# Convolution bands over four slots, and the mean products in the up product's banks

### What is the reference?

```python
x = x + _L0_conv_ref(_gn(x), ...)      # group norm with 32 groups of 3 channels
...
s0, s1, s2 = jnp.split(x, 3, axis=1)   # 32 channels each
s1 = _dwconv(s1 + s0, dw_w0, dw_b0)    # 3x3 depthwise
s2 = _dwconv(s2 + s1, dw_w1, dw_b1)
x = jnp.concatenate([s0, s1, s2], axis=1)
y = _ln(x_flat, ln1_g, ln1_b)          # over the channels: needs their mean
```

### What was edited?

A band takes four slots in place of three: the taps go over them as 3, 2, 2, 2, with slots of their own for GpSimd's additions, and the convolution starts seven slots earlier (FIRST_CONV 47 in place of 40). The statistics for the group norm keep three slots a band. The two mean products write to banks 0 and 1 of the up product's PSUM (hid_ps) in place of sm_ps; they stand behind the second variance in TensorE's program, and ScalarE's copy of them at the end of its slot. The group step's product moves behind the second variance too, one slot earlier, with its copy further down in VectorE's slot. The ring u has two buffers in place of three.

```diff
-    SXR, XBR, S0R, UR, CR, MR = 3, 2, 4, 3, 2, 2
+    SXR, XBR, S0R, UR, CR, MR = 3, 2, 4, 2, 2, 2
...
-    FIRST_CONV = 40
+    FIRST_CONV = 47
...
         def band_at(s, off):
             b, j = divmod(s + FIRST_CONV - off, BT)
-            return (TILES * b + j // 3, j % 3) if 0 <= b < BLOCKS and j < 3 * TILES else (None, None)
+            return (TILES * b + j // 4, j % 4) if 0 <= b < BLOCKS else (None, None)
+        def stats_at(s):
+            b, j = divmod(s + FIRST_CONV - STATS, BT)
+            return (TILES * b + j // 3, j % 3) if 0 <= b < BLOCKS and j < 3 * TILES else (None, None)
...
-        NORM, XSUM, CONV1, CSUM = -6, -5, 6, 10
+        NORM, XSUM, CONV1, CSUM = -6, -5, 7, 12
...
@@ GpSimd
                         tt(xb[:, n % XBR, 1, :], xb[:, n % XBR, 0, :], xb[:, n % XBR, 1, :], ALU.add).then_inc(xsum, 1)
+                    if p == 3:
                         pool.wait_ge(normed[2], n + 1)
...
-                    n, p = band_at(s, 3)
+                    n, p = band_at(s, 4)
...
-                    if p == 1:
+                    if p == 2:
                         wait_n(pool, m_pe[1], n - UR + 1)
                         tt(u[:, n % UR, :], s0[:, n % S0R, :], cv[0][:, n % CR, :], ALU.add).then_inc(usum, 1)
...
@@ ScalarE: from before the norm to behind the second square of the second variance
-                    for k, off, step in ((0, XSUM, 2), (1, CSUM, 0)):
...
-                            ac(mrow[k][:, n % MR, :], sm_ps[0:IB, 0:T], ACT.Identity).then_inc(m_act[k], 1)
...
+                    for k, off, step in ((0, XSUM, 3), (1, CSUM, 0)):
...
+                            ac(mrow[k][:, n % MR, :], hid_ps[0:IB, k, 0:T], ACT.Identity).then_inc(m_act[k], 1)
...
@@ VectorE
-                def tap_of(k, s, off, kw):
+                TAPS = (((0, 1, 2), (3, 4, None), (5, 6, None), (7, 8, None)),
+                        ((0, 1, 2), (None, 3, 4), (None, 5, 6), (None, 7, 8)))
+                def tap_of(k, s, off, place):
...
@@ TensorE, the up product
                         wait(pe, h_ok, t)
+                        rows_read(s - 1)
                         for m in range(HB):
...
@@ TensorE, the mean products: from before the third spread of roots to here
-                        mm(sm_ps[0:IB, 0:T], const("image_mean"), xb[:, n % XBR, 2, :], start=True, stop=True).then_inc(m_pe[0], 1)
...
-                        rows_read(s)
+                        group_read(s - 1)
...
                         variance(hi2[:, :], lo2[:, :]).then_inc(n2_var, 1)
+                    n, p = band_at(s, XSUM)
+                    if p == 3:
+                        wait_n(pe, m_act[0], n)
+                        pe.wait_ge(xsum, 2 * n + 2)
+                        mm(hid_ps[0:IB, 0, 0:T], const("image_mean"), xb[:, n % XBR, 2, :], start=True, stop=True).then_inc(m_pe[0], 1)
+                    n, p = band_at(s, CSUM)
+                    if p == 0:
+                        wait_n(pe, m_act[1], n)
+                        pe.wait_ge(csum, n + 1)
+                        mm(hid_ps[0:IB, 1, 0:T], const("image_mean"), u[:, n % UR, :], start=True, stop=True).then_inc(m_pe[1], 1)
```

More of the change, by code:

```diff
@@ L737, in _ @@
                 for s in SLOTS:
-                    n, p = band_at(s - 1, STATS)
+                    n, p = stats_at(s - 1)
                     if n is not None and n >= TILES and 3 * n + p + SXR < 3 * BANDS:
@@ L747, in _ @@
                     n, p = band_at(s - 1, XSUM)
-                    if p == 2:
+                    if p == 3:
                         sp.wait_ge(m_act[0], n + 1)
@@ L920, in _ @@
                         ac(hi3[:, :], x3_t(all_ch, t), ACT.Square, scale=C ** -0.5).then_inc(n3_hi, 1)
+                    for k, off, step in ((0, XSUM, 3), (1, CSUM, 0)):
+                        n, p = band_at(s, off)
+                        if p == step:
+                            act.wait_ge(m_pe[k], n + 1)
+                            if n >= MR:
+                                act.wait_ge(m_st[k], 16 * (n - MR + 1))
+                            ac(mrow[k][:, n % MR, :], hid_ps[0:IB, k, 0:T], ACT.Identity).then_inc(m_act[k], 1)
             @block.vector
@@ L996, in chains @@
                             b_step(i, name)
-                def tap_of(k, s, off, kw):
-                    n, kh = band_at(s, off)
-                    if n is None or (k == 1 and n < TILES):
+                TAPS = (((0, 1, 2), (3, 4, None), (5, 6, None), (7, 8, None)),
+                        ((0, 1, 2), (None, 3, 4), (None, 5, 6), (None, 7, 8)))
+                def tap_of(k, s, off, place):
+                    n, p = band_at(s, off)
+                    if n is None or TAPS[k][p][place] is None or (k == 1 and n < TILES):
                         return
-                    t = n % TILES
+                    t, at_ = n % TILES, TAPS[k][p][place]
+                    kh, kw = divmod(at_, 3)
                     ready = (in0, in1)[k]
[L1005 to L1012, removed]
+                    if at_ == 0:
+                        if n >= CR:
+                            dve.wait_ge(cv_st[k], 64 * (n - CR + 1))
+                            dve.wait_ge((usum, csum)[k], n - CR + 1)
+                        dve.wait_ge(ready, n + 1)
+                    if at_ == 6 and t < TILES - 1:
+                        dve.wait_ge(ready, n + 2)
                     o, src = as_rows(cv[k][:, n % CR, :]), rows(pad[k], t, kh, kw)
-                    at_ = 3 * kh + kw
                     wait_n(dve, tap[k], 9 * n + at_)
@@ L1020, in tap_of, with pair_of_taps @@
                     ins.then_inc(tap[k], 1)
-                def pair_of_taps(s, kw):
-                    tap_of(0, s, 0, kw)
-                    tap_of(1, s, CONV1, kw)
+                def pair_of_taps(s, place):
+                    tap_of(0, s, 0, place)
+                    tap_of(1, s, CONV1, place)
                 def group_step(b, name):
@@ L1090, in _ @@
                     chains(s, 2, b=("proj",))
[L1091 to L1094, removed]
                     if has(s + LT):
@@ L1110, in _ @@
                         tt(y3_t(CM, t), x3_t(all_ch, t), x_ps[0:CM, 0:T], ALU.mult).then_inc(n3_y, 1)
-                    n, p = band_at(s, STATS)
+                    n, p = stats_at(s)
                     if n is not None and n >= TILES:
@@ L1117, in _ @@
                         nc.vector.bn_stats(stats[:, p, n % TILES, :], sx[:, k % SXR, :]).then_inc(st_ok, 1)
+                    for off, names in ((GROUPS, ("aggr", "sq", "moment")), (GROUPS + 1, ("gsq", "gvar", "var")), (GROUPS + 2, ("shift",))):
+                        b = block_at(s, off)
+                        if b is not None:
+                            for name in names:
+                                group_step(b, name)
                     if chain_e(s, 0) is not None and chain_b(s, 0) is not None:
@@ L1131, in _ @@
                         ts(var2[:, :], sm_ps[0:CH, VAR:VAR + NCH], 0.0, EPS_CONV, ALU.max, ALU.add).then_inc(n2_cp, 1)
+                    b = block_at(s, GROUPS)
+                    if b is not None:
+                        group_step(b, "copy")
                     chains(s, 1, b=("keyed",))
@@ L1142, in _ @@
                         stt(x3_t(all_ch, t), x_ps[0:CM, 0:T], proj1_b[:, 0:1], x3_t(all_ch, t), ALU.add, ALU.add).then_inc(f_x4, 1)
[L1143 to L1149, removed]
                     pair_of_taps(s + 1, 0)
@@ L1197, in e_link, with group_read @@
                     last.then_inc(e_pe, 1)
[L1199 to L1205, removed]
                 def rows_read(s):
-                    wait_n(pe, m_act[0], xsum_done(s))
+                    wait_n(pe, m_act[0], sum(1 for q in range(SLOTS[0], s + 1) if band_at(q, XSUM)[1] == 3))
                     wait_n(pe, m_act[1], sum(1 for q in range(SLOTS[0], s + 1) if band_at(q, CSUM)[1] == 0))
+                def group_read(s):
+                    b = block_at(s, GROUPS)
+                    if b is not None:
+                        pe.wait_ge(g_dve, at(b, G_DVE, "copy"))
                 def links(s, off, b=None, e=None):
@@ L1260, in _ @@
                         wait(pe, n2_cp, s)
-                        rows_read(s - 1)
+                        group_read(s - 1)
                     links(s, 1, b="gw", e="proj")
@@ L1377, in _ @@
                         variance(hi2[:, :], lo2[:, :]).then_inc(n2_var, 1)
+                    n, p = band_at(s, XSUM)
+                    if p == 3:
+                        wait_n(pe, m_act[0], n)
[6 more added lines that the diff above has]
+                        mm(hid_ps[0:IB, 1, 0:T], const("image_mean"), u[:, n % UR, :], start=True, stop=True).then_inc(m_pe[1], 1)
+                    b = block_at(s, GROUPS)
+                    if b is not None:
+                        wait(pe, n3_cp, s - 1)
+                        wait(pe, n2_cp, s + 1)
+                        links_read(s, 3, b="mix")
+                        links_read(s, 1, b="raw", e="mix")
```

(8 more changed lines are left out.)

### What does the profiler show before the change?

One profiled execution on the slowest core, in us unless ns is written; L12 is line 12 of the kernel. 1 busy time (PEld: TensorE's weight loads), 2 busy tenths in 40 slices (PEclk: granted clock), 3 DMA queues, 4 the chain that ended last, 5 costly groups with the idle time before them and its releaser, 6 DMA issues. The chain is left out here.

```text
span 2391.9 us, 38668 instructions
## 1 busy us (share of the span) xinstructions
PE 2100.5 (88%) x11874; PEld 1360.4 (57%) x11874; DVE 1698.1 (71%) x3131; ACT 1315.5 (55%) x1713; POOL 1476.8 (62%) x1187
## 2 busy tenths in 40 slices
PE   3276488999998999999999999998779999999984
PEld 2133355666665666666666666665457666666642
DVE  4575877677888767888765665554335779999988
ACT  0212245666655666656666666656312777776784
POOL 1344466767875768877655555544244778897952
PEclk9987599999999999999999999999855999999998
DMA  5555521133331222321211111111021112333335
GB/s 122 124 143 134 125 61 44 42 95 103 84 94 44 61 71 68 83 56 53 56 49 45 45 45 45 33 30 30 26 76 41 33 36 79 101 101 95 96 94 178
DMA packets 119522, 175.99 MB, mean 74 GB/s; under 512 B 25621, under 2 KB 118682, under 8 KB 118938
## 3 DMA queue, kind: packets, MB, share of 16 engines
q1 hardware_dynamic: 119322, 173.53, 27.0%
HBM read 116.24 MB, written 57.19 MB: 73 GB/s over the span
## 5 line engine op out<-in xcount | busy, mean ns | idle before, releaser
L1019 DVE SCALAR_TENSOR_TENSOR cv<-pad,taps,cv 128x448 f32<-128x448 f32 x392 | 306.3, 808 | 2.2
L1270 PE MATMUL hid_ps<-mid_y,up 98*128 98x448 f32 x672 | 287.2, 564 | 21.4 <-DVE mid_y L1062 19.1
L797 POOL TENSOR_TENSOR root<-var,consts 112x4 f32<-112x4 f32 x112 | 137.4, 1227 | 230.0 <-DVE var L1081 229.9
L1369 PE MATMUL yz_ps<-h,down 128*97 128x448 f32 x672 | 271.9, 540 | 0.0
L801 POOL TENSOR_TENSOR lo<-sq,hi 97x448 bf16<-97x448 f32 x112 | 115.7, 1033 | 170.5 <-ACT hi L879 170.5
L1160 PEld LDWEIGHTS x_ps<-consts,root 112*97 112x97 f32 x1344 | 167.0, 166 | 87.6 <-issue 61.6
L1601 DVE TENSOR_REDUCE g_top<-g_pre_ps 128x1 f32<-128x1344 f32 x105 | 163.5, 1557 | 66.5 <-PE g_pre_ps L1629 66.5
L868 ACT ACTIVATE h<-hid_ps 128x1344 f32<-128x1344 f32 x112 | 144.7, 1292 | 118.5 <-PE hid_ps L1270 117.8
L918 ACT ACTIVATE sq<-x 97x448 f32<-97x448 f32 x112 | 64.6, 577 | 262.3 <-DVE x L1127 262.3
L1160 PE MATMUL x_ps<-consts,root 112*97 112x112 f32 x1344 | 192.4, 265 | 13.7 <-POOL root L815 9.4
L1508 POOL TENSOR_SCALAR g_h_cut<-g_h 128x448 f32<-128x448 f32 x105 | 144.7, 1378 | 95.7 <-ACT g_h L1549 93.0
(11 more groups left out here) (260 smaller groups left out, 5563.7 us busy)
## 6 DMA issues: line engine op xcount, KB each, us to landing
xb<-in_x SPq DMA_DIRECT2D x112, 168.0 KB, 3.5
xc<-conv_stream SPq DMA_DIRECT2D x112, 168.0 KB
xin<-in_x SPq DMA_DIRECT2D x112, 168.0 KB
ffn_stream<-x SPq DMA_DIRECT2D x105, 168.0 KB
g_x<-ffn_stream SPq DMA_DIRECT2D x105, 168.0 KB
g_xf<-ffn_stream SPq DMA_DIRECT2D x105, 168.0 KB, 2.7
out<-g_o SPq DMA_DIRECT2D x105, 168.0 KB, 2.5
sx<-in_x SPq DMA_DIRECT2D x252, 56.0 KB, 2.0
```

The costliest lines, as they stand in the source:

```text
L797: tt(root3[:, :], var3[:, :], half, ALU.pow).then_inc(n3_pw, 1)
L1019: ins = stt(o, src, taps[:, k, at_:at_ + 1], o, ALU.mult, ALU.add)
L1270: last = mm(hid_ps[:, m, 0:T], up[:, 128 * m:128 * m + 128], y2[0:CX, :], start=True, stop=True)
L1369: last = mm(y_ps[0:CM, 0:T], down[:, m, :], h[:, m, :], start=(m == 0), stop=(m == HB - 1))
```

### What were the times without the change?

| | |
|---|---|
| time, median of 3 | 2401.78 us (2399.86 to 2411.32) |
| the profiled execution | 2393.69 us, its span 2391.9 us |
| TensorE busy | 2100.5 us (88%) |
| VectorE busy | 1698.1 us (71%) |
| GpSimd busy | 1476.8 us (62%) |
| ScalarE busy | 1315.5 us (55%) |
| granted TensorE clock, mean | 0.932 |
| first and last start of line 1062 (once a slot, 112 times) | 296.0 and 1696.5 us |

### What happened to the run time?

New time over old: 1.0192, so slower.

The kernel after takes 2450.71 us (median of 4, 2448.72 to 2455.68) beside 2403.53 us before (2399.86 to 2411.32). The ratio is 1.0192, with a 95% interval from 1.0170 to 1.0214: slower by 47 us. The profiled execution after has a span of 2450.5 us, 58.6 us more than the one before; the execution profiled before (2393.69 us) lies some 10 us under its median, so differences between the traces add up to more than 47 us.

The account below looks back on a forecast made before the run. The prediction took VectorE and TensorE together to pace the slots with convolution. A gain of 51 us there (67 slots at 0.76 us) less 5 us in the head made 46 us, or 2356 us, between 2320 and 2395 in 8 cases of 10.

Parts of the forecast that it names:

- Four slots give VectorE slack, and a slot falls from 12.96 to 12.2 us: Slots with convolution: VectorE's work falls from 11.4 to 10.3 us a slot; 67 slots gain 0.76 us each, 51 us.
- Mean products behind the second variance help: Mid-slot on TensorE: moving them removes waits of 8.5 and 4.1 us ahead of them; no separate gain given.
- ScalarE's later copy costs half a microsecond: End of ScalarE's slot: the copy delays the next exponential by about half a microsecond in two of four slots.
- The head loses 5 us: Head before the full slots: seven slots more, but only three quarters of a band more work, 5 us lost.
- The rival: Head bound by chains between engines: seven slots add 35 us, full slots gain 15, 2422 us; slower by over 0.5%: 0.10.
- The split group step shortens the dip at 700 to 800 us: At 700 to 800 us, TensorE 91% busy at clock 0.94: splitting the group step should shorten the dip; no size given.

### Why was the prediction wrong?

The main cause of the slowdown is the place of the mean products in TensorE's program. The change put each one ahead of the last product of a slot. With nothing changed but that, the products put behind that last product, the kernel took 2399.7 us in place of 2450.7; their new PSUM bank and ScalarE's later copy stayed, so these are not the cause. With the products moved and the bands left at three slots it took 2468.1 us, beside 2406.7 us of the kernel before on the same chip.

The prediction took the products' new place for a gain and put no cost on it: that is the step that turned the sign. Forecast and traces lie some 105 us apart (46 us less was forecast, the trace shows 58.6 more). Of these the place of the products makes 54, the gain in the full slots (13 to 68 of the 112, in which convolution and main work run side by side) that did not come (51 forecast, 14 measured with the products behind the last one) 37, and the head with the first 12 slots 11.

How 0.92 us of TensorE's time become some 2 us a slot is in the trace of the kernel after. (In the 56 slots from 13 to 68 the move of the product saves 54 us, 770.0 against 715.7, and 26 of them hold a product. 22 of these get 1.7 us shorter each, 37 us in all; the nine slots at a lower granted clock get 26 us shorter together; some others get longer.) The mean product delays the slot's last product and so VectorE's eviction of it, and the tap behind it (one of VectorE's convolution steps) meets GpSimd's additions under way: 1.71 us, elsewhere 3.10 us, for a tap that takes 0.68 alone. mid_y, the input of the up product, comes late, the up product waits up to 1.9 us, and in some slots runs at a clock of 0.60 behind that wait: 4.22 us in place of 2.52. With no tap between that eviction and mid_y the wait for mid_y was 6.2 us in all, down from 49.5, and the time 2426.8 us; the rest of the loss stayed, as TensorE then waited for the taps elsewhere.

The Trainium skill, page "SBUF — State Buffer", section "Who interferes with whom", says that a VectorE instruction with two inputs in SBUF contends with a GpSimd instruction that reads SBUF, and that whichever issues first keeps the shared pair for its whole length. The trace agrees: a tap reads pad and cv, and it is the later one of tap and subtraction that is stretched, the tap (1.71 us) when it starts behind, GpSimd (1.53 in place of 1.04 us) when the tap starts ahead. One thing goes against it: the tap was also held behind GpSimd's next addition, though by the trace it had started 0.09 us ahead of that one.

Point by point:

- **Four slots give VectorE slack, and a slot falls from 12.96 to 12.2 us (failed).** The prediction summed VectorE's work to 11.4 us a slot, set it beside TensorE's 11.5 us and took the balance for the bound. But 11.5 us is TensorE's work in a slot without convolution: in the slots 13 to 68 of the kernel before it was busy 697 of 729 us, 12.4 us a slot, so that shorter waits could give back 0.6 us a slot at most. Four slots a band alone left the full slots at 13.05 us (13.02 before) and the kernel at 2408.7 us beside 2406.7. In the kernel before, most slots without a mean product ran at 11.6 to 12.5 us with taps in them, and the slots 13, 16, 41 and 44, with two mean products each, took 14.5 us. Even with the products behind the slot's last product a slot took 12.78 us, a gain of 0.24 us (0.4 with the trace before set at its median) and not 0.76. In these runs what a slot lost followed which instruction stood ahead of which, and not VectorE's sum.
- **Mean products behind the second variance help (failed, and made the loss).** The waits of 8.5 and 4.1 us ahead of them did go. But the prediction priced only the wait that was removed, and not what stands behind the new place: there the products delay the last product, an eviction, the taps and mid_y, in 26 of 56 slots. This term was taken as a gain and costs 54 us there, more than the 40.7 us by which these slots grew.
- **ScalarE's later copy costs half a microsecond.** It did not show: TensorE's list of waits after the change names no instruction of ScalarE, and with the products behind the last product of the slot, where the copy still stands at the end of ScalarE's program, a slot took 12.78 us.
- **The head loses 5 us (failed).** It lost 18.6 us (the first mid_y started at 314.6 us and not at 296.0), of which the first 12 slots gave 2.9 back. The prediction counted work, but a band of the head is a ring between engines. The rival it named, seven slots at about 5 us, had the right place and not the reason: with ScalarE's copy put behind the next norm, at the same number of slots, 11.6 of the 18.6 us came back. What makes the other 7 us is open.
- **The split group step shortens the dip at 700 to 800 us.** It did in the kernel after. Before, the two slots with the group step there took 16.05 and 16.73 us; after, the one slot that holds it took 14.9 us, no more than its neighbours with a mean product. With the products behind the slot's last product that slot took 18.4 us, at a mean granted clock of 0.80.

The rival, a head longer by 35 us and 15 us gained in the slots, was nearer to the time with its 2422 us than the forecast, but by luck: the head lost half of that, and the slots lost 41 us.

### What carries over to other kernels?

In a pipeline of fixed programs, price a moved instruction by what stands behind its new place, along every engine to the start of the next slot, and not only by the wait that it leaves. Where VectorE and GpSimd both work near a handover, look at which of them starts first: a delay of 0.9 us turned the order round, and the loser was on TensorE's path. Sums of busy time say how much slack there could be; a table of slot lengths, with the slots that hold the extra instruction marked, says where the time goes, and would have shown here that the slots with mean products were the long ones (14.1 us on average in the kernel before, the others 12.2), and TensorE's busy time in the same slots how little there was to gain.

### What did the runs show of the hardware?

A tap of 0.68 us took 3.10 us when it started 0.6 us into the first of three GpSimd instructions in a row (1.03, 1.14 and 1.13 us): it did not get in between them, and ended 0.5 us behind the third. And a wait of 1.79 us in TensorE's work was followed by a stretch at a granted clock of 0.60; after other waits of the same length the clock stayed at 1.00. Of 17 waits of 1.7 to 1.9 us ahead of the up product, 9 brought such a stretch and 8 did not.
